# Two graph-attention layers on one core: the second layer's mask and key term made by one VectorE operation in place of two on POOL

## The chip, the cores and the metric

One NeuronCore of a Trainium2 chip runs the whole kernel. The metric is the device time of one execution in microseconds (us); each version has several runs, of which the median counts. The engines are TensorE (PE, with its weight loads PEld), VectorE (DVE), ScalarE (ACT), GpSimd (POOL) and SyncE (SP), which issues the transfers.

## What is computed

Four graph layers, each followed by a residual and a layer normalisation, over x of 8 batches x 1024 nodes x 64 channels and a 0/1 adjacency of 8 x 1024 x 1024 (int32). The change is in the second layer. Cut to what matters, with the first beside it:

```python
# layer 0
h = relu(fa[:, :, None, :] + fb[:, None, :, :])
att = einsum('bijo,o->bij', h, W2)
att = softmax(att + where(adj > 0, 0.0, -1e22), axis=-1)
# layer 1
vu = edge_attr @ U2;  iv = edge_attr @ W2
lr = leaky_relu(vu[:, :, None, :] + iv[:, None, :, :], 0.2)
scores = einsum('bijc,c->bij', lr, yita[:, 0])
alpha = softmax(where(edge_adj > 0, scores, -1e12), axis=2)
agg = act(einsum('bij,bjc->bic', alpha, edge_attr))
emb = act((agg + (1 + beta) * edge_attr) @ linW.T + linb)
```

A leaky relu is written as 0.2 z + 0.8 relu(z). The part 0.2 z splits into a term of the query, which the softmax takes out, and a term of the key, one number for each column j. That is the key term (TB) which is added to the mask.

## The kernel before, in words

`additive_layers` (L36) runs both of the first two layers in one pipeline. A tile is 128 query rows x 1024 keys; eight tiles are a batch, 8 batches a layer, so 128 tiles k = 0 to 127, the last 64 of them in the second layer. Each tile has 16 groups p. A group holds four arrays of hidden units (128 x 1024, float32), relu(B + a), in a ring of six slots. ScalarE makes one or two of the four (`act_share`, L26), VectorE the other two or three by tensor_scalar (`hidden_units`, L335 to L345; ScalarE's at L262 to L271), 38 of 64 in a tile of the second layer and 39 in the first. TensorE weighs them with a selecting matrix (`hidden_group`, L229 to L239), four 32-column quarters of the array side by side, into the scores psS in PSUM; the trace has 16 matmul instructions for a group, 256 for a tile.

Behind the scores comes the softmax, one tile late. VectorE's `masked_min` (L347) adds the mask to the scores and takes the row minimum (the signs are turned) at p = 5 of the next tile, behind hidden group 5. ScalarE takes the exponential at p = 7 (L294). TensorE transposes at p = 4 of its own order (`turn`, L203), the two halves are copied at p = 10 (ScalarE L301, VectorE `copy_high` L356), and TensorE weighs the rows with them a tile later (`weigh`, L216). At fixed places, written out in AHEAD and BEHIND (L68, L69), TensorE does jobs for the next batch (turn_x, queries, keys, and key_rows in the second layer) and for the last one (fold, and turn_u and linear in the second layer). VectorE finishes a batch by `batch_steps` (L411 to L427).

Each engine runs its program in order; nothing is reordered. SP loads adjacency tile k (512 KB) into one of two buffers once mask k - 2 has been made (L107 to L111). POOL makes the mask into one of two buffers (`make_mask`, L121 to L136), as soon as the tile has landed and the masked minimum of tile k - 2 has freed the buffer. In the first layer that is one operation (L128), adj * -1e30 + 1e30. In the second it is that operation (L131) and then, behind a wait for it and in the first tile of a batch for the key rows, an addition of TB (L136). Once in a batch POOL also makes the inverse deviation (L138 to L143). `additive_constants` (L442) scales the selecting matrices and the factor of the key rows once.

After both layers come a column layer (`column_layer`, L944) and a heads' layer (`heads_layer`, L462), which the change doesn't touch.

Of the kernel before, what the change touches and what calls it, by code (L numbers as in the profile page):

```python
# [9 lines left out]
ALU = mybir.AluOpType  # L10
ACT = mybir.ActivationFunctionType

P = 128
C = 64
HALF = 512
NEG = -1.0e30
LOWEST = -3.0e38
EPS = 1e-5
GAT_SLOPE = 0.2
L2_SLOPE = 0.01  # L20

GROUPS = 16
SLOTS = 6
# [12 lines left out]
def additive_layers(nc, adj, X, rest, later, w, buf, small, ident, nb, n):  # L36


    tiles = n // P
    G = 2 * nb  # L40
    K = G * tiles
    B2, A2, xT, uT, hidden = buf["B2"], buf["A2"], buf["xT"], buf["uT"], buf["hidden"]
    adj_in, mask, Z, PT, OT, y = buf["adj_in"], buf["mask"], buf["Z"], buf["PT"], buf["OT"], buf["y"]
    TB = buf["TB"]
# [38 lines left out]
    done = lambda *job: place[job] + 1  # L83
    halves = [slice(C * h, C * h + C) for h in range(2)]

    with ExitStack() as ctx:
        sem = lambda s: ctx.enter_context(nc.semaphore("a" + s))
        psS = [ctx.enter_context(nc.psum_tensor(f"apsS{i}", [P, n], F32)) for i in range(2)]
# [3 lines left out]
        adj_loaded = [sem(f"adj_loaded{i}") for i in range(2)]  # L92
        later_loaded = sem("later_loaded")
        rest_loaded, mask_ready, min_ready, probs_ready = sem("rest_loaded"), sem("mask_ready"), sem("min_ready"), sem("probs_ready")
        hid_dve, hid_act, hid_used = sem("hid_dve"), sem("hid_act"), sem("hid_used")
        turned, copied_low, copied_high = sem("turned"), sem("copied_low"), sem("copied_high")
        weighed, o_out = sem("weighed"), sem("o_out")
        aux_made, aux_out, mask_made = sem("aux_made"), sem("aux_out"), sem("mask_made")
        inverted, leaky, u_ready, lin_leaky = sem("inverted"), sem("leaky"), sem("u_ready"), sem("lin_leaky")
        y_ready, stats_ready, var_ready, eps_added, rstd_ready, centred, x_written = (  # L100
            sem("y_ready"), sem("stats_ready"), sem("var_ready"), sem("eps_added"), sem("rstd_ready"),
# [3 lines left out]
        @block.sync  # L105
        def _(sp):
            for k in range(K):  # L107
                if k >= 2:
                    sp.wait_ge(mask_ready, k - 1)
                m = k % (nb * tiles)  # L110
                sp.dma_start(adj_in[:, k % 2, :], adj[m * P:(m + 1) * P, :]).then_inc(adj_loaded[k % 2], 16)  # L111
                if k == 1:
                    sp.dma_start(*rest).then_inc(rest_loaded, 16)
                if k == 4:
                    for dst, src in later:
                        sp.dma_start(dst, src).then_inc(later_loaded, 16)
            sp.wait_ge(later_loaded, 16 * len(later))

        @block.gpsimd
        def _(gp):  # L120
            def make_mask(k):  # L121
                gp.wait_ge(adj_loaded[k % 2], 16 * (k // 2 + 1))
                if k >= 2:
                    gp.wait_ge(min_ready, k - 1)
                gp.nop(nofuse=True)
                m, row = k - nb * tiles, k // tiles % 2
                if m < 0:
                    gp.tensor_scalar(mask[:, k % 2, :], adj_in[:, k % 2, :], NEG, -NEG, ALU.mult,  # L128
                                     ALU.add).then_inc(mask_ready, 1)
                    return  # L130
                gp.tensor_scalar(mask[:, k % 2, :], adj_in[:, k % 2, :], NEG, -NEG, ALU.mult,  # L131
                                 ALU.add).then_inc(mask_made, 1)
                if m % tiles == 0:
                    gp.wait_ge(aux_out, done("key_rows", k // tiles))
                gp.wait_ge(mask_made, m + 1)
                gp.tensor_tensor(mask[:, k % 2, :], mask[:, k % 2, :], TB[:, row, :], ALU.add).then_inc(mask_ready, 1)  # L136

            def inverse_deviation(g):  # L138
                gp.wait_ge(var_ready, g + 1)
                gp.nop(nofuse=True)  # L140
                gp.tensor_scalar(vare, mv[:, :, 1], EPS, 1.0, ALU.add, ALU.mult).then_inc(eps_added, 1)
                gp.wait_ge(eps_added, g + 1)
                gp.tensor_tensor(rstd, vare, halfc, ALU.pow).then_inc(rstd_ready, 1)  # L143

            for k in range(K):
                g, j = divmod(k, tiles)
                make_mask(k)
                if g >= 1 and j == (3 if g - 1 < nb else 5):
                    inverse_deviation(g - 1)
            inverse_deviation(G - 1)  # L150
# [183 lines left out]
        def _(dve):  # L334
            def hidden_units(k, p):  # L335
                g, j = divmod(k, tiles)
                if j == 0 and p == 0:
                    dve.wait_ge(aux_out, done("keys", g))
                if k * GROUPS + p >= SLOTS:
                    dve.wait_ge(hid_used, k * GROUPS + p - SLOTS + 1)  # L340
                for q in range(4):
                    if q not in act_share(g // nb, p):
                        pair = j * (P // 2) + GROUPS * q + p
                        dve.tensor_scalar(hidden[:, (k * GROUPS + p) % SLOTS, q, :], B2[:, g % 2, :],  # L344
                                          A2[:, g % 2, pair:pair + 1], 0.0, ALU.add, ALU.max).then_inc(hid_dve, 1)  # L345

            def masked_min(k):  # L347
                dve.wait_ge(hid_used, (k + 1) * GROUPS)
                dve.wait_ge(mask_ready, k + 1)
                if k >= 1:  # L350
                    dve.wait_ge(turned, 2 * k)
                dve.nop(nofuse=True)
                dve.tensor_tensor_reduce(out=Z, in0=psS[k % 2][:, :], in1=mask[:, k % 2, :], scale=1.0, scalar=-LOWEST,  # L353
                                         op0=ALU.add, op1=ALU.min, accum_out=lowest(k)).then_inc(min_ready, 1)

            def copy_high(k):  # L356
                dve.wait_ge(turned, 2 * k + 2)
                if k >= 1:
                    dve.wait_ge(weighed, k)
                dve.tensor_copy(PT[:, HALF:n], psT[:, HALF:n]).then_inc(copied_high, 1)  # L360
# [50 lines left out]
            def batch_steps(g, j, p):  # L411
                if (j, p) == (2, 10):
                    scale(g)
                if g < nb:
                    if (j, p) == (2, 14):
                        add_rows(g)
                    if (j, p) == (4, 13):
                        normalise(g)
                else:
                    if (j, p) == (2, 14):  # L420
                        leaky_rows(g)
                    if (j, p) == (4, 3):
                        linear_out(g)
                    if (j, p) == (4, 14):
                        add_rows(g)
                    if (j, p) == (6, 13):
                        normalise(g)  # L427

            for k in range(K + tiles):
                g, j = divmod(k, tiles)  # L430
                for p in range(GROUPS):
                    if k < K:
                        hidden_units(k, p)
                    if 1 <= k < K + 1 and p == SLOTS - 1:
                        masked_min(k - 1)
                    if 1 <= k < K + 1 and p == 10:
                        copy_high(k - 1)
                    if g >= 1:
                        batch_steps(g - 1, j, p)


def additive_constants(nc, w, ycol):  # L442

    with ExitStack() as ctx:
        block = ctx.enter_context(nc.Block())

        @block.vector
        def _(dve):
            dve.tensor_scalar(w["sel"][0], w["sel"][0], -1.0, None, ALU.mult)
            dve.tensor_scalar(w["sel"][1], w["sel"][1], GAT_SLOPE - 1.0, None, ALU.mult)  # L450
            dve.tensor_scalar(w["u"], ycol.to_broadcast([P, P]), -GAT_SLOPE, None, ALU.mult)
            dve.tensor_scalar(w["beta1"], w["beta1"], 1.0, None, ALU.add)
            dve.tensor_tensor(w["fold"], w["ident"][:, 0:C], w["ident"][:, C:P], ALU.add)

# [362 lines left out]
def build(nc, a, out, nb, n, stages=4):  # L817
    tiles = n // P
    adj = a["adj"]
    with ExitStack() as ctx:  # L820
# [8 lines left out]
        with ExitStack() as gat:  # L829
# [19 lines left out]
            for i, name in enumerate(("L0_gnn_W2", "L1_gnn_yita")):  # L849
# [7 lines left out]
                     lin_b=lin_b[:, :], beta1=beta[:, :], fold=fold[:, :], ident=ident[:, :])  # L857
            additive_constants(nc, w, ycol[:, :])
            additive_layers(nc, adj, X, x_rows(tiles, nb * tiles), later, w, buf, small, ident[:, :], nb, n)
        cur = 0  # L860
        if stages == 2:
# [82 lines left out]
def column_layer(nc, adj, w, w3, raw, later, adj_in3, adj_loaded3, X, XN, buf, small, ident, identb, nb, n):  # L944
# [15 lines left out]
    with ExitStack() as ctx:  # L960
# [283 lines left out]
        def _(act):  # L1244
# [10 lines left out]
            def leaky(k):  # L1255
# [3 lines left out]
                if k >= 8:  # L1259
                    act.wait_ge(weighed, (k - 8) // 2 + 1)  # L1260
                act.activation(Y[:, k % 8, :], U[:, k % 2, :], ACT.Prelu, bias=f1(k),
                               alpha=L2_SLOPE).then_inc(leaky_ready, 1)

# [58 lines left out]
```

## Time and profile before

| | us |
|---|---|
| three runs: median (lowest to highest) | 5681.18 (5678.61 to 5690.53) |
| the profiled execution: its own time | 5678.31 |
| its span, first to last instruction | 5676.5 |
| PE busy | 5440.4 (96%) |
| DVE busy | 5369.9 (95%) |
| ACT busy | 5168.9 (91%) |
| POOL busy | 910.0 (16%) |
| masked minimum of tile 0, of tile 64, of tile 127 at | 56.3, 1989.3, 3921.4 |

Times are of one execution. In the order of time a row gives its start, its length, the engine, the line, the operation, what it writes <- what it reads, and how many instructions of that kind follow each other (x12); in brackets stands the idle time ahead of it and who ended it. A row's length is from the first start to the last end, and the ends of matmuls are modelled, so a distance between two starts says more than a length. Instructions of one engine overlap a little: an operation of 747 ns can follow its like after 662 ns. PEclk is the clock that TensorE was granted, as a part of the full one.

### The profile page before, as it was taken

How to read it: one execution, taken by the hardware profiler on the slowest of the kernel's cores; microseconds unless marked ns; L12 is line 12 of the kernel's file. 1: busy time of each engine (PE TensorE's matmuls, PEld its weight loads, DVE VectorE, ACT ScalarE, POOL GpSimd, SP SyncE). 2: the span in 40 equal slices, each digit the busy share in tenths (PEclk: the TensorE clock that was granted, in tenths of full speed). 3: DMA queues.
4: the chain of work that ended last, by engine and by line, in shares of the span. 5: the costliest groups of instructions: out<-in, count | busy, mean ns of one | idle time of the engine just before them, and what ended most of it. 6: DMA issues, size and time to landing. Idle time of an engine off the chain costs nothing. (4 is left out here: it accounts for less than half of the span.)

```text
span 5676.5 us, 138460 instructions
## 1 busy us (share of the span) xinstructions
PE 5440.4 (96%) x58420; PEld 2185.1 (38%) x58420; DVE 5369.9 (95%) x8069; ACT 5168.9 (91%) x6089; POOL 910.0 (16%) x890
## 2 busy tenths in 40 slices
PE   8999999999999999999999999998879999999998
PEld 2333333333333333333333333333445445455454
DVE  8999999999999999999999999997769999999998
ACT  8999999999999999999999999996868888888887
POOL 0000000000000011111111111111312322222323
PEclk9999999999999999999999999998879999999999
DMA  1000000000000000000000000001511111111100
GB/s 44 20 20 16 20 20 17 20 20 19 17 20 19 17 20 17 20 20 16 20 16 19 20 16 20 18 18 46 167 57 33 33 33 31 31 33 33 34 29 15
DMA packets 144973, 156.56 MB, mean 28 GB/s; under 512 B 52263, under 2 KB 119591, under 8 KB 144359
## 3 DMA queue, kind: packets, MB, share of 16 engines
q1 hardware_dynamic: 143398, 147.56, 9.0%
q8 instruction: 468, 7.67, 0.6%
q14 instruction: 147, 1.20, 0.1%
q10 hardware_dynamic: 960, 0.13, 0.0%
HBM read 137.18 MB, written 2.10 MB: 25 GB/s over the span
## 5 line engine op out<-in xcount | busy, mean ns | idle before, releaser
L344 DVE TENSOR_SCALAR a_hidden<-a_B,a_A 128x1024 f32<-128x1024 f32 x4928 | 3547.3, 795 | 65.5 <-PE apsS L235 52.8
L270 ACT ACTIVATE a_hidden<-a_B,a_A 128x1024 f32<-128x1024 f32 x3264 | 3479.5, 1139 | 142.5 <-PE apsS L235 138.4
L235 PE MATMUL apsS<-a_hidden,a_w_sel 128*32 128x512 f32 x32768 | 3556.7, 593 | 8.8 <-DVE a_hidden L344 8.6
L235 PEld LDWEIGHTS apsS<-a_hidden,a_w_sel 128*32 128x32 f32 x32768 | 1046.0, 110 | 2407.0 <-issue 2051.0
L627 PE MATMUL m3S<-xT,Q 64*128 64x512 f32 x2048 | 597.3, 658 | 133.8 <-ACT x_even L671 90.3
L643 PE MATMUL m3O<-ZT,Xr 32*64 32x256 f32 x16384 | 578.8, 414 | 4.3 <-DVE ZT L720 4.3
L671 ACT ACTIVATE x_even<-m3S,bias 128x512 f32<-128x512 f32 x684 | 434.3, 689 | 142.7 <-PE m3S L627 120.5
L643 PEld LDWEIGHTS m3O<-ZT,Xr 32*64 32x64 f32 x16384 | 359.6, 142 | 318.4 <-issue 219.6
L720 DVE STREAM_TRANSPOSE ZT<-x_even 128x1024 f32<-128x1024 f32 x342 | 421.5, 1236 | 54.9 <-ACT x_even L680 50.5
L711 DVE CUSTOM_DVE_ANT_0 x_even<-x_even,mask 128x1024 f32<-128x1024 f32 x342 | 440.4, 1322 | 6.2 <-ACT x_even L671 5.9
L680 ACT ACTIVATE x_even<-x_even,low 128x1024 f32<-128x1024 f32 x342 | 394.0, 1152 | 0.0
L128 POOL TENSOR_SCALAR a_mask<-a_adj_in 128x1024 f32<-128x1024 int32 x64 | 90.3, 1411 | 1649.3 <-DVE small L353 1428.2
L131 POOL TENSOR_SCALAR a_mask<-a_adj_in 128x1024 f32<-128x1024 int32 x64 | 90.8, 1419 | 1537.0 <-issue 1537.0
L627 PEld LDWEIGHTS m3S<-xT,Q 64*128 64x128 f32 x2048 | 162.1, 190 | 334.4 <-ACT x_even L671 174.2
L671 ACT ACTIVATE Z<-m3S,bias 128x512 f32<-128x512 f32 x340 | 215.9, 689 | 62.0 <-PE m3S L627 50.7
L720 DVE STREAM_TRANSPOSE ZT<-Z 128x1024 f32<-128x1024 f32 x170 | 210.1, 1236 | 26.5 <-ACT Z L680 24.4
L711 DVE CUSTOM_DVE_ANT_0 Z<-Z,mask 128x1024 f32<-128x1024 f32 x170 | 219.1, 1323 | 0.1
L680 ACT ACTIVATE Z<-Z,low 128x1024 f32<-128x1024 f32 x170 | 195.9, 1152 | 0.0
L299 ACT ACTIVATE a_Z<-a_Z,small 128x1024 f32<-128x1024 f32 x128 | 145.5, 1137 | 40.8 <-DVE small L353 40.8
L136 POOL TENSOR_TENSOR a_mask<-a_mask,a_TB 128x1024 f32<-128x1024 f32 x64 | 172.2, 2690 | 5.9
L353 DVE CUSTOM_DVE_ANT_0 a_Z<-apsS,a_mask 128x1024 f32<-128x1024 f32 x128 | 156.1, 1220 | 5.3 <-PE apsS L235 5.3
L212 PE MATMUL apsT<-ident,a_Z 128*128 128x128 f32 x1024 | 139.8, 279 | 1.8 <-ACT a_Z L299 1.8
(156 smaller groups left out, 2949.0 us busy)
## 6 DMA issues: line engine op xcount, KB each, us to landing
a_adj_in<-adj SPq DMA_DIRECT2D x128, 512.0 KB, 3.6
adj_in<-adj SPq DMA_DIRECT2D x128, 512.0 KB, 4.0
Xr<-x_odd SPq DMA_DIRECT2D x128, 64.0 KB, 2.6
out<-yn SPq DMA_DIRECT2D x64, 32.0 KB, 1.5
x_even<-x SPq DMA_DIRECT2D x1, 256.0 KB, 2.8
wqT<-L_wqT SPq DMA_DIRECT2D x1, 130.0 KB, 4.3
wkT<-L_wkT SPq DMA_DIRECT2D x1, 130.0 KB, 4.4
wvT<-L_wvT SPq DMA_DIRECT2D x1, 130.0 KB, 4.5
```

Source lines behind the costliest of these rows:

```text
L136: gp.tensor_tensor(mask[:, k % 2, :], mask[:, k % 2, :], TB[:, row, :], ALU.add).then_inc(mask_ready, 1)
L235: last = pe.matmul(psS[k % 2][32 * q:32 * q + 32, h * HALF:(h + 1) * HALF], w["sel"][layer][:, 30 - 2 * p:62 - 2 * p], hidden[:, (k * GROU ...
L270: act.activation(hidden[:, (k * GROUPS + p) % SLOTS, q, :], B2[:, g % 2, :], ACT.Relu, bias=A2[:, g % 2, pair:pair + 1]).then_inc(hid_act, 1)
L299: act.activation(Z, Z, ACT.Exp, bias=lowest(k), scale=-1.0, accum_out=den[:, g % 2, j:j + 1]).then_inc(probs_ready, 1)
L344: dve.tensor_scalar(hidden[:, (k * GROUPS + p) % SLOTS, q, :], B2[:, g % 2, :], A2[:, g % 2, pair:pair + 1], 0.0, ALU.add, ALU.max).then_i ...
L353: dve.tensor_tensor_reduce(out=Z, in0=psS[k % 2][:, :], in1=mask[:, k % 2, :], scale=1.0, scalar=-LOWEST, op0=ALU.add, op1=ALU.min, accum_ ...
L627: last = pe.matmul(psS[(at + e) % 3][:, :], Q[rows, t % 2, h, :], xT[rows, b % 2, half * HALF:(half + 1) * HALF], start=True, stop=True)
L643: last = pe.matmul(psO[C * e:C * e + C, a, 0:32 * HEADS], Xr[rows, b % 2, at * C:(at + 1) * C], ZT[rows, m % 3, at, :], start=step == 0, s ...
L671: act.activation(Z(k, e)[:, half * HALF:(half + 1) * HALF], psS[(4 * k + 2 * half + e) % 3][:, :], ACT.Prelu, bias=bias[:, b % 2, head:hea ...
L680: act.activation(Z(k, e), Z(k, e), ACT.Exp, bias=low[:, k % 4, e:e + 1], scale=-1.0, accum_out=den[:, m % 8, 2 * h + e:2 * h + e + 1]).the ...
L711: dve.tensor_tensor_reduce(out=Z(k, e), in0=Z(k, e), in1=mask[:, m % 2, :], scale=1.0, scalar=-LOWEST, op0=ALU.add, op1=ALU.min, accum_out ...
L720: dve.transpose(ZT[:, m % 3, :, at:at + 32], Z(k, e).rearrange("p (b i) -> p b i", i=32)).then_inc(turned, 1)
```

## The change

In the second layer POOL makes no masks any more. VectorE makes them, one operation a tile behind hidden group 8 of the same tile: (adj == 0) + TB, 1 where there is no edge and 0 where there is one, plus the key term. For the 1 to mask, scores and key term are held at 2^-64 of their size: the constants of the second layer's selecting matrix and of the key rows are divided by 2^64, and the masked minimum multiplies by 2^64 in that layer. The semaphore mask_made goes. Masks of the first layer stay as they are on POOL.

```diff
@@ -18,6 +18,7 @@
 EPS = 1e-5
 GAT_SLOPE = 0.2
 L2_SLOPE = 0.01
+UNIT = 2.0 ** 64
 
 GROUPS = 16
 SLOTS = 6
@@ -95,7 +96,7 @@
         hid_dve, hid_act, hid_used = sem("hid_dve"), sem("hid_act"), sem("hid_used")
         turned, copied_low, copied_high = sem("turned"), sem("copied_low"), sem("copied_high")
         weighed, o_out = sem("weighed"), sem("o_out")
-        aux_made, aux_out, mask_made = sem("aux_made"), sem("aux_out"), sem("mask_made")
+        aux_made, aux_out = sem("aux_made"), sem("aux_out")
         inverted, leaky, u_ready, lin_leaky = sem("inverted"), sem("leaky"), sem("u_ready"), sem("lin_leaky")
         y_ready, stats_ready, var_ready, eps_added, rstd_ready, centred, x_written = (
             sem("y_ready"), sem("stats_ready"), sem("var_ready"), sem("eps_added"), sem("rstd_ready"),
@@ -123,17 +124,7 @@
                 if k >= 2:
                     gp.wait_ge(min_ready, k - 1)
                 gp.nop(nofuse=True)
-                m, row = k - nb * tiles, k // tiles % 2
-                if m < 0:
-                    gp.tensor_scalar(mask[:, k % 2, :], adj_in[:, k % 2, :], NEG, -NEG, ALU.mult,
-                                     ALU.add).then_inc(mask_ready, 1)
-                    return
-                gp.tensor_scalar(mask[:, k % 2, :], adj_in[:, k % 2, :], NEG, -NEG, ALU.mult,
-                                 ALU.add).then_inc(mask_made, 1)
-                if m % tiles == 0:
-                    gp.wait_ge(aux_out, done("key_rows", k // tiles))
-                gp.wait_ge(mask_made, m + 1)
-                gp.tensor_tensor(mask[:, k % 2, :], mask[:, k % 2, :], TB[:, row, :], ALU.add).then_inc(mask_ready, 1)
+                gp.tensor_scalar(mask[:, k % 2, :], adj_in[:, k % 2, :], NEG, -NEG, ALU.mult, ALU.add).then_inc(mask_ready, 1)
 
             def inverse_deviation(g):
                 gp.wait_ge(var_ready, g + 1)
@@ -144,7 +135,8 @@
 
             for k in range(K):
                 g, j = divmod(k, tiles)
-                make_mask(k)
+                if g < nb:
+                    make_mask(k)
                 if g >= 1 and j == (3 if g - 1 < nb else 5):
                     inverse_deviation(g - 1)
             inverse_deviation(G - 1)
@@ -344,13 +336,21 @@
                         dve.tensor_scalar(hidden[:, (k * GROUPS + p) % SLOTS, q, :], B2[:, g % 2, :],
                                           A2[:, g % 2, pair:pair + 1], 0.0, ALU.add, ALU.max).then_inc(hid_dve, 1)
 
+            def mask_and_keys(k):
+                dve.wait_ge(adj_loaded[k % 2], 16 * (k // 2 + 1))
+                if k % tiles == 0:
+                    dve.wait_ge(aux_out, done("key_rows", k // tiles))
+                dve.scalar_tensor_tensor(out=mask[:, k % 2, :], in0=adj_in[:, k % 2, :], scalar=0.0,
+                                         in1=TB[:, k // tiles % 2, :], op0=ALU.is_equal, op1=ALU.add).then_inc(mask_ready, 1)
+
             def masked_min(k):
                 dve.wait_ge(hid_used, (k + 1) * GROUPS)
                 dve.wait_ge(mask_ready, k + 1)
                 if k >= 1:
                     dve.wait_ge(turned, 2 * k)
                 dve.nop(nofuse=True)
-                dve.tensor_tensor_reduce(out=Z, in0=psS[k % 2][:, :], in1=mask[:, k % 2, :], scale=1.0, scalar=-LOWEST,
+                dve.tensor_tensor_reduce(out=Z, in0=psS[k % 2][:, :], in1=mask[:, k % 2, :],
+                                         scale=UNIT if k >= nb * tiles else 1.0, scalar=-LOWEST,
                                          op0=ALU.add, op1=ALU.min, accum_out=lowest(k)).then_inc(min_ready, 1)
 
             def copy_high(k):
@@ -433,6 +433,8 @@
                         hidden_units(k, p)
                     if 1 <= k < K + 1 and p == SLOTS - 1:
                         masked_min(k - 1)
+                    if nb * tiles <= k < K and p == 8:
+                        mask_and_keys(k)
                     if 1 <= k < K + 1 and p == 10:
                         copy_high(k - 1)
                     if g >= 1:
@@ -447,8 +449,8 @@
         @block.vector
         def _(dve):
             dve.tensor_scalar(w["sel"][0], w["sel"][0], -1.0, None, ALU.mult)
-            dve.tensor_scalar(w["sel"][1], w["sel"][1], GAT_SLOPE - 1.0, None, ALU.mult)
-            dve.tensor_scalar(w["u"], ycol.to_broadcast([P, P]), -GAT_SLOPE, None, ALU.mult)
+            dve.tensor_scalar(w["sel"][1], w["sel"][1], (GAT_SLOPE - 1.0) / UNIT, None, ALU.mult)
+            dve.tensor_scalar(w["u"], ycol.to_broadcast([P, P]), -GAT_SLOPE / UNIT, None, ALU.mult)
             dve.tensor_scalar(w["beta1"], w["beta1"], 1.0, None, ALU.add)
             dve.tensor_tensor(w["fold"], w["ident"][:, 0:C], w["ident"][:, C:P], ALU.add)
 
```

## Rows read from the trace of the kernel before

**Rows 1.** The page: its first line.

```profile
span 5676.5 us, 138460 instructions
```

**Rows 2.** Stretches: a batch of each layer; start:end and length, then busy us by engine.

```profile
1420.71:1662.62 241.91, 241.91 (x2288) 82.39 (x2285) 234.40 (x358) 229.60 (x230) 14.47 (x10) 1.00 0.06 19
2915.37:3161.42 246.05, 245.51 (x2324) 84.07 (x2320) 245.77 (x354) 235.97 (x240) 35.92 (x19) 1.00 0.06 18
```

**Rows 3.** Order of time, PE, first layer.

```profile
1420.71 1.09 PE L225 MATMUL apsO<-a_PT,x_even 128*64 128x128 f32 x16
...
1422.76 27.67 PE L235 MATMUL apsS<-a_hidden,a_w_sel 128*32 128x512 f32 x256
1450.36 1.09 PE L225 MATMUL apsO<-a_PT,x_even 128*64 128x128 f32 x16
...
1542.28 1.09 PE L225 MATMUL apsO<-a_PT,x_even 128*64 128x128 f32 x16
...
1573.67 1.09 PE L225 MATMUL apsO<-a_PT,x_even 128*64 128x128 f32 x16
```

**Rows 4.** Order of time, PE, second layer.

```profile
2917.42 1.92 PE L235 MATMUL apsS<-a_hidden,a_w_sel 128*32 128x512 f32 x16
2919.88 25.96 PE L235 MATMUL apsS<-a_hidden,a_w_sel 128*32 128x512 f32 x240 [0.54 <-DVE a_hidden L344]
...
3026.75 13.94 PE L235 MATMUL apsS<-a_hidden,a_w_sel 128*32 128x512 f32 x128
```

**Rows 5.** Waits, 1989 to 3921 us: engine, line, releaser: us in total, times, longest.

```profile
PE apsS L235 <- DVE a_hidden L344: 5.3, 8, 1.5
```

**Rows 6.** Order of time, DVE, first layer, behind a masked minimum.

```profile
1444.66 8.82 DVE L344 TENSOR_SCALAR a_hidden<-a_B,a_A 128x1024 f32<-128x1024 f32 x12
```

**Rows 7.** Order of time, DVE, second layer.

```profile
2543.14 1.22 DVE L353 CUSTOM_DVE_ANT_0 a_Z<-apsS,a_mask 128x1024 f32<-128x1024 f32 x1
...
2544.29 10.96 DVE L344 TENSOR_SCALAR a_hidden<-a_B,a_A 128x1024 f32<-128x1024 f32 x12
...
2555.77 14.65 DVE L344 TENSOR_SCALAR a_hidden<-a_B,a_A 128x1024 f32<-128x1024 f32 x22
2570.34 0.68 DVE L395 TENSOR_TENSOR a_y<-apsT,a_lin_b 128x512 f32<-128x512 f32 x1
...
2596.06 9.33 DVE L344 TENSOR_SCALAR a_hidden<-a_B,a_A 128x1024 f32<-128x1024 f32 x14
```

**Rows 8.** Order of time, POOL, second layer.

```profile
2544.52 1.42 POOL L131 TENSOR_SCALAR a_mask<-a_adj_in 128x1024 f32<-128x1024 int32 x1 [27.86 <-issue]
2546.03 2.71 POOL L136 TENSOR_TENSOR a_mask<-a_mask,a_TB 128x1024 f32<-128x1024 f32 x1
...
2596.91 2.56 POOL L143 TENSOR_TENSOR a_rstd<-a_vare,small 128x8 f32<-128x8 f32 x1
```

**Rows 9.** Groups by line, 100 to 3900 us: busy us, mean ns of one.

```profile
L387 DVE SCALAR_TENSOR_TENSOR a_y<-a_y 128x512 f32<-128x512 f32 x7 | 4.8, 684 | 0.0
```

**Rows 10.** DMA issues: KB each, median us from issue to landing.

```profile
a_adj_in<-adj SPq DMA_DIRECT2D x128, 512.0 KB, 3.6
```

**Rows 11.** Order of time, PE, second layer, weighings from 2423 to 3900 us.

```profile
2423.79 1.09 PE L225 MATMUL apsO<-a_PT,x_odd 128*64 128x128 f32 x16
...
3653.82 1.09 PE L225 MATMUL apsO<-a_PT,x_odd 128*64 128x128 f32 x16
...
3775.32 1.09 PE L225 MATMUL apsO<-a_PT,x_odd 128*64 128x128 f32 x16
...
3807.17 1.09 PE L225 MATMUL apsO<-a_PT,x_odd 128*64 128x128 f32 x16
...
3900.05 1.09 PE L225 MATMUL apsO<-a_PT,x_odd 128*64 128x128 f32 x16
```

**Rows 12.** Stretch in the heads' layer: busy us by engine, then PEclk, DMA share, GB/s.

```profile
4500.00:5000.00 500.00, 456.50 (x6992) 250.00 (x6992) 468.75 (x645) 436.81 (x726) 143.84 (x197) 0.95 0.11 31
```

## The prediction

> **What bounds the kernel now.** I read the span, then one batch of each additive layer engine by engine, then TensorE's order of time, then VectorE's and GpSimd's. The profiled execution spans 5676.5 us [rows 1]; its own time is 5678.3 us, and the median of the three runs shown is 5681.2 us, 2.9 us more. Terms are worked out against the 5678.3 us, and what they save is taken off the median.
>
> A batch of eight tiles takes 241.91 us in the first additive layer and 246.05 us in the second [rows 2]. In the first TensorE is busy in all of it and VectorE in 234.40 us. In the second VectorE is busy in 245.77 us, TensorE in 245.51 us and ScalarE in 235.97 us: two engines lie within 0.3 us of one another. Which one gives the time decides what the change is worth, so TensorE's floor comes first.
>
> In the first layer a tile with no job for a projection or a finished batch takes 1450.36 - 1420.71 = 29.65 us from one weighing to the next, and its 256 matmuls of hidden units stand in one run of 27.67 us [rows 3], 1.73 us for each group of 16. Nothing holds TensorE there at the full granted clock. In the second layer the run is the same for eight groups (13.94 us for 128), but once in a batch it breaks: 16 matmuls start at 2917.42 and the next group at 2919.88, 2.46 us later instead of 1.73, with VectorE's hidden units as the releaser [rows 4]. That is 0.73 us lost in a batch, so TensorE's own batch is 246.05 - 0.73 = 245.32 us. The waits of the whole layer agree in kind: TensorE waited for VectorE's hidden units 8 times, 5.3 us in view, at most 1.5 [rows 5]. (The view starts to count an idle stretch at the modelled end of a matmul, so the distance of starts gives more than the wait.)
>
> Why VectorE is that late shows in one tile of each layer. In the first, the 12 hidden units behind the masked minimum take 8.82 us [rows 6]. In the second they take 10.96 us [rows 7]. Undisturbed ones follow each other every (2570.34 - 2555.77) / 22 = 0.662 us, so twelve would take 12 x 0.662 + 0.08 = 8.03 us: the first layer loses 0.79 us, the second 2.93 us. In that stretch POOL makes the mask: 1.42 us, then 2.71 us for the key term [rows 8]. So VectorE stands still for about 71% of POOL's 4.13 us.
>
> **The change part by part.**
> *POOL's two operations go.* In 64 tiles VectorE gets back 2.93 us each, 23.4 us a batch.
> *One VectorE operation comes.* The trace of before shows no scalar_tensor_tensor of 1024 elements and none that reads int32. Nearest is the same instruction on 512 elements, 684 ns [rows 9]; the masked minimum, which also reads two 1024-element inputs, lasts 1.22 us and occupies 2544.29 - 2543.14 = 1.15 us [rows 7]. From below, the price can't be under the 0.68 us of half its size; from above I take POOL's two-input add over the same tiles, 2.71 us [rows 8]. I take 1.15 us, the row with its number of elements, engine and inputs: 9.2 us a batch.
> *Sum for VectorE:* 246.05 - 23.4 + 9.2 = 231.8 us a batch against TensorE's 245.32. At the upper end of the price, 2.71 us, it is 246.05 - 23.4 + 21.7 = 244.3, still below TensorE. VectorE therefore stops being the bound at either end.
> *Place of the operation.* POOL's hold lies right behind the masked minimum, ahead of group 6, which is the group TensorE is seen to wait for. The new operation stands behind group 8. From group 6 on VectorE is 2.93 us earlier in each tile, from group 9 on still 2.93 - 1.15 = 1.78 us, and that adds up tile by tile until it has filled the ring of six slots. At no point is it later than before. Queued behind the new operation are group 9 and the half copy at p = 10; their reader, TensorE, is held by neither, since VectorE is ahead.
> *Its waits.* The adjacency tile lands 3.6 us after its issue [rows 10]. SP now issues it once VectorE has made the mask of two tiles earlier, some 59 us before its use, where before POOL freed it about a tile earlier still; the cover is 55 us. The key rows are copied two thirds of a batch ahead. Both cost nothing. The mask buffer is freed by the masked minimum on the same engine, so its wait disappears.
> *SP's loads, the reader of the mask, ScalarE's copy of the key rows.* The masks come a tile later than POOL made them; the masked minimum reads them 13 groups later, 22 us. Nothing.
> *Constants.* The two factors divided by 2^64 and the scale of the minimum are immediates of instructions that exist already: nothing.
> *POOL's other work* (variance to inverse deviation, once a batch) stays. Here the Trainium skill speaks against a light view of it: SBUF — State Buffer, section "Who interferes with whom", has a VectorE instruction with two SBUF inputs, or in its two-port mode, and a GpSimd instruction exclude one another for their whole length. The trace beside it: a power operation of 2.56 us on POOL starts at 2596.91, within 14 hidden units that take 9.33 us, which is 14 x 0.662 + 0.06 [rows 7, 8]. So those cost VectorE nothing here. By that rule up to 2.6 us a batch would be lost on VectorE, which the 13.5 us between it and TensorE would take in.
>
> **The sum.** From the weighing at 2423.79 to that at 3653.82 there are five batches, 1230.03 us, against 5 x 245.32 = 1226.6: 3.4 us of waits. The last eight tiles, 3653.82 to 3900.05, take 246.23 us [rows 11]. They hold no projections, so TensorE has less to do while VectorE has as much. Their floor: eight tiles of 29.65 (237.2), the fold's 1573.67 - 1542.28 - 29.65 = 1.74 [rows 3], and the turn and the linear map of the last batch, 3807.17 - 3775.32 - 29.65 = 2.20 [rows 11]: 241.1 us. There 5.1 us were lost. Ahead of 2423.79 VectorE was still living on its lead, at most 0.2 us. Together 3.4 + 5.1 + 0.1 = 8.6 us. With VectorE 13.5 us a batch under TensorE, as in the first layer (7.5 us there, and no wait), I expect all of it back. The time is 5678.3 - 8.6 = 5669.7 for an execution like the profiled one, or 5681.2 - 8.6 = 5672.6 us as a median. That is 0.15%; about 0.2%, or 11.4 us, is what a measurement of this kernel can tell from no change.
>
> **The rivals.**
> *VectorE alone is the bound (3%).* Then the saving is 64 x 1.78 = 114 us and the time 5567 us. For it: VectorE is busy in 245.77 of 246.05 us. Against it: runs of matmuls as tight as in the first layer, with 0.73 us missing in a batch.
> *The waits stay (5%).* The new operation stands ahead of group 9 and could make TensorE wait there as it did at group 6; gain 0 to 3 us, 5678 to 5681 us. Against it: the account above, in which VectorE is earlier everywhere. The same time would come if POOL's hold weren't what delays VectorE.
> *The later layers take it back (7%, of which 4% slower).* The heads' layer runs at a mean granted clock of 0.95 [rows 12], between full and half level by turns. It starts 8.6 us earlier, and its half-clock stretches fall on other matmuls. A mean clock lower by 0.01 costs 0.01 / 0.95 x (5676.5 - 3921.4) = 18 us over what follows the last masked minimum of these two layers, net 9 us slower: 5690 us. It ends as slower by over 0.2% from a loss of 20 us on. For it: the same kernel ran from 5678.6 to 5690.5 us. Against it: the inputs and the order of that layer are as before. The opposite sign is as likely, and takes the gain past 11.4 us.
> *The operation is slow on int32.* VectorE passes its old load only above 2.93 us for one. At 4.3 us, over any row here, a batch would be 246.05 - 23.4 + 34.4 = 257.1, 88 us slower over eight. Under 1%, in the 4%.
>
> **How the numbers follow.** The forecast, waits gone and the rest alike, holds 85%. Its saving of 8.6 us lies 2.8 us from the bound, and the three runs shown spread over 12 us, so a part of it reads as faster. Faster by over 0.2%: 25% (3 from the first rival, 3 from the clock's good side, 19 from the forecast's scatter). Within: 71%. Slower: 4%. The range: below, 8.6 us more than the saving worked out, or 5664; above, a saving of nothing with the median as before, 5681. The price of the operation moves neither end, as both its ends leave TensorE the bound.
>
> **What would show it.** After: a batch of the second layer of 245.3 us, VectorE busy about 233 us in it and idle for TensorE, no idle stretch of TensorE behind hidden units; 12 hidden units behind the minimum in 8.0 us; the new operation at 1.22 us, occupying 1.15; the last eight tiles at 241.1 us; the first layer unchanged at 241.91. The step is wrong if the batch stays at 246, or falls below 245.2, or if the new operation is longer than 2.9 us.

## The result, and the profile after

The changed kernel takes 5672.9 us (median of 16 runs, 5669.0 to 5678.4) against 5682.2 us for the kernel before (16 runs, 5675.1 to 5690.5): a ratio of 0.9984, with a 95% interval of 0.9977 to 0.9990. That is 9.3 us less, 8.6 us forecast. The profiled execution took 5674.1 us. Executions that took over 1.5% longer than the fastest of the same kernel are left out of all that follows: one of 6373 us with one more operation a tile, and one of 10963 us of the kernel before.

First the line that answers to [rows 1] and, below it, VectorE's operations on the mask: times are the shortest, median and longest in ns, then the first and the last start in us.

```profile
span 5672.2 us, 138332 instructions
```

```profile
L352 DVE CUSTOM_DVE_ANT_0 a_Z<-apsS,a_mask x128: 1204/1216/1224, 56.3 to 3912.4; 128x1024 f32<-128x1024 f32 x128
L343 DVE SCALAR_TENSOR_TENSOR a_mask<-a_adj_in,a_TB x64: 1204/1216/1227, 1963.3 to 3890.2; 128x1024 f32<-128x1024 int32 x64
```

The masked minimum of tile 64, which opens the second layer:

```profile
1988.96 1.22 DVE L352 CUSTOM_DVE_ANT_0 a_Z<-apsS,a_mask 128x1024 f32<-128x1024 f32 x1
```

The new operation lasts 1216 ns. From the minimum of tile 64 to that of tile 127 it is 3912.4 - 1989.0 = 1923.4 us, where it was 3921.4 - 1989.3 = 1932.1: 8.6 us less. The minimum of tile 64 itself comes 0.4 us earlier, in the layer that the change leaves alone; it came at 1988.8 to 1990.1 us in the profiles, so this is scatter. The span, though, is only 4.3 us shorter. What follows that minimum took 5672.2 - 3912.4 = 1759.8 us here and 5676.5 - 3921.4 = 1755.1 us in the profile of before. Whether those 4.6 us were taken back by the change or are scatter is a question for the experiments.

One batch of the second layer, from one masked minimum to the one eight tiles later, in the columns of [rows 2] (length, then busy us of PE, PEld, DVE, ACT, POOL):

```profile
2722.68:2967.99 245.31, 245.31 (x2324) 84.31 (x2320) 234.98 (x363) 236.62 (x240) 3.08 (x2) 1.00 0.06 19
```

TensorE is busy in all of it, as in the first layer. VectorE is busy in 235.0 us and not in 245.8, POOL in 3.1 and not in 35.9. The batch takes 245.31 us, the floor of 245.32 that was worked out from [rows 2, 4].

VectorE's order of time in one tile answers to [rows 7]:

```profile
2540.80 1.21 DVE L352 CUSTOM_DVE_ANT_0 a_Z<-apsS,a_mask 128x1024 f32<-128x1024 f32 x1
2541.95 0.08 DVE L352 DVE_READ_ACCUMULATOR2_ANT small<- 128x1 f32 x1
2541.95 4.72 DVE L336 TENSOR_SCALAR a_hidden<-a_B,a_A 128x1024 f32<-128x1024 f32 x7
2546.59 1.22 DVE L343 SCALAR_TENSOR_TENSOR a_mask<-a_adj_in,a_TB 128x1024 f32<-128x1024 int32 x1
2547.72 3.40 DVE L336 TENSOR_SCALAR a_hidden<-a_B,a_A 128x1024 f32<-128x1024 f32 x5
2551.04 0.68 DVE L360 COPY a_PT<-apsT 128x512 f32<-128x512 f32 x1
2552.98 1.42 DVE L336 TENSOR_SCALAR a_hidden<-a_B,a_A 128x1024 f32<-128x1024 f32 x2 [1.26 <-PE apsS L227]
2554.70 12.38 DVE L336 TENSOR_SCALAR a_hidden<-a_B,a_A 128x1024 f32<-128x1024 f32 x18 [0.30 <-PE apsS L227]
```

Seven hidden units behind the minimum take 4.72 us, five more behind the new operation 3.40: 8.12 us with one pipeline's end more, where twelve took 10.96. The new operation occupies 2547.72 - 2546.59 = 1.13 us. Behind the copy VectorE now stands idle for 1.26 and then 0.30 us, both times for TensorE: it has caught up with the ring of slots. In [rows 7] there is no idle time at all.

TensorE's weighings over the last eight tiles answer to [rows 11], and the run of 256 matmuls to [rows 4]:

```profile
2914.03 1.09 PE L217 MATMUL apsO<-a_PT,x_odd 128*64 128x128 f32 x16
2915.05 1.09 PE L204 MATMUL apsT<-ident,a_Z 128*128 128x128 f32 x8
2916.07 27.67 PE L227 MATMUL apsS<-a_hidden,a_w_sel 128*32 128x512 f32 x256
...
3649.95 1.09 PE L217 MATMUL apsO<-a_PT,x_odd 128*64 128x128 f32 x16
...
3891.09 1.09 PE L217 MATMUL apsO<-a_PT,x_odd 128*64 128x128 f32 x16
```

```profile
2423.41 1.09 PE L217 MATMUL apsO<-a_PT,x_odd 128*64 128x128 f32 x16
```

The run that [rows 4] shows broken behind its first 16 matmuls is whole, 27.67 us. The last eight tiles take 3891.09 - 3649.95 = 241.14 us in place of 246.23, and the five batches ahead of them 3649.95 - 2423.41 = 1226.5 us in place of 1230.0. The waits of TensorE for hidden units of VectorE [rows 5] are gone from the second layer's list.

### The profile page after: what moved, and what is told of

Read it like the earlier page. It is cut to its first block and busy times, and to the rows that moved or that the text cites. A ratio compares the mean times of both kernels' runs of the same rounds, so it can differ in the third digit from the quotient of the medians.

```text
span 5672.2 us, 138332 instructions
## 1 busy us (share of the span) xinstructions
PE 5443.2 (96%) x58420; PEld 2191.4 (39%) x58420; DVE 5282.4 (93%) x8133; ACT 5173.5 (91%) x6089; POOL 640.4 (11%) x762
## 5 line engine op out<-in xcount | busy, mean ns | idle before, releaser
L336 DVE TENSOR_SCALAR a_hidden<-a_B,a_A 128x1024 f32<-128x1024 f32 x4928 | 3388.2, 756 | 140.0 <-PE apsS L227 121.2
L127 POOL TENSOR_SCALAR a_mask<-a_adj_in 128x1024 f32<-128x1024 int32 x64 | 90.5, 1414 | 1648.8 <-DVE small L352 1400.2
L615 PEld LDWEIGHTS m3A<-Wvp,OT 128*128 128x128 f32 x1024 | 119.1, 191 | 49.0 <-issue 49.0
```

What stands on the lines that cost most here:

```text
L615: last = pe.matmul(psA[:, h * C:(h + 1) * C], OT[:, h, :], w["Wvp"][:, h, :], start=True, stop=True)
```

## The experiments

Each ran beside the kernel before on the same chip. Ratios are to it. Where a batch is given, it is the one from the masked minimum of tile 88 to that of tile 96.

**Without POOL's addition.** The second layer's scores lack their key term in this kernel.

```diff
                 if k >= 2:
                     gp.wait_ge(min_ready, k - 1)
                 gp.nop(nofuse=True)
-                m, row = k - nb * tiles, k // tiles % 2
...
-                gp.tensor_tensor(mask[:, k % 2, :], mask[:, k % 2, :], TB[:, row, :], ALU.add).then_inc(mask_ready, 1)
+                gp.tensor_scalar(mask[:, k % 2, :], adj_in[:, k % 2, :], NEG, -NEG, ALU.mult,
+                                 ALU.add).then_inc(mask_ready, 1)
```

> The kernel before without POOL's addition of the key term (so the second layer's scores lack that term); POOL's mask of 1.42 us stays. Theory (VectorE held for 2.93 us a tile, 0.79 of it by the mask, and TensorE's floor at 245.3 us a batch): VectorE's load falls by 8 x 2.14 = 17.1 to 228.9 us a batch, so a batch takes 245.3 us, the last masked minimum comes at 3912.4 as in the changed kernel, 9 us before 3921.4, and the time is 9 us under the kernel before. Rival (VectorE's load alone sets the time): 17.1 us a batch, 137 us less in all. Rival (the gain of the change came from elsewhere, not from POOL's hold): 3921.4 and no change.

Measured: 5675.0 us, ratio 0.9987 (0.9978 to 0.9996). The first line of the page, the batch and the masked minima:

```profile
span 5678.6 us, 138388 instructions
```

```profile
2722.49:2967.80 245.31, 245.31 (x2324) 84.31 (x2320) 232.46 (x355) 236.59 (x240) 14.47 (x10) 1.00 0.06 19
```

```profile
L344 DVE CUSTOM_DVE_ANT_0 a_Z<-apsS,a_mask x128: 1210/1218/1232, 56.3 to 3912.2; 128x1024 f32<-128x1024 f32 x128
```

The batch is at TensorE's floor and the last minimum at 3912.2 us, as in the changed kernel. Taking off the addition alone gives the whole gain, and here too TensorE has no wait for VectorE's hidden units left in the second layer. VectorE's load as the only bound is out: 17 us a batch less of it gave 0.7. The stretch behind that minimum took 5678.6 - 3912.2 = 1766.4 us here, in later layers that are the same as before.

**POOL's hold moved, not removed.** The kernel before, with one wait more in the second layer:

```diff
                 if k >= 2:
                     gp.wait_ge(min_ready, k - 1)
+                if k >= nb * tiles:
+                    gp.wait_ge(hid_dve, dve_until(k - 1, 8))
                 gp.nop(nofuse=True)
```

> The kernel before with both POOL operations kept, but started in the second layer only when VectorE has made hidden group 8, so that the hold of 2.93 us no longer stands ahead of group 6. Theory (it is VectorE's sum that counts, 246.05 us a batch): batch 246.0 to 246.1 us, last masked minimum at 3920 to 3922, time within 2 us of the kernel before; TensorE now waits at a later group than 6. Rival (only the place of the hold mattered, since TensorE was seen waiting at group 6): the waits go, last masked minimum at 3912 to 3914, 8 us less.

Measured: 5671.2 us, ratio 0.9984 (0.9975 to 0.9993). It is as fast as the changed kernel, with both POOL operations in it, and my expectation failed. Taken alone this speaks for the rival, that only the place counted. The order of time says more; POOL's rows of a tile, then VectorE's around them, then the batch:

```profile
2916.72 3.97 POOL L133 TENSOR_SCALAR a_mask<-a_adj_in 128x1024 f32<-128x1024 int32 x1 [23.82 <-DVE a_hidden L346]
2920.84 2.64 POOL L138 TENSOR_TENSOR a_mask<-a_mask,a_TB 128x1024 f32<-128x1024 f32 x1
```

```profile
2911.74 8.04 DVE L346 TENSOR_SCALAR a_hidden<-a_B,a_A 128x1024 f32<-128x1024 f32 x12
2919.69 0.69 DVE L362 COPY a_PT<-apsT 128x512 f32<-128x512 f32 x1
2920.29 19.64 DVE L346 TENSOR_SCALAR a_hidden<-a_B,a_A 128x1024 f32<-128x1024 f32 x26
```

```profile
2723.80:2969.10 245.30, 245.30 (x2324) 84.31 (x2320) 242.15 (x354) 236.66 (x240) 51.51 (x18) 1.00 0.06 19
```

Compare with [rows 7, 8]. POOL's first operation starts within a train of hidden units and lasts 3.97 us, not 1.42: now POOL is the one that stands. The twelve hidden units take 8.04 us, undisturbed. Its end at 2920.69 comes 1.00 us behind 2919.69, when VectorE starts the copy out of PSUM. In the kernel before it ends at 2544.52 + 1.42 = 2545.94, 0.99 us behind the start of the second hidden unit (2544.29 + 0.66 = 2544.95), the one that is then held up. So its work proper seems to take 1.0 us, and here 0.6 us of that lie under the copy. The 26 hidden units behind it take 19.64 us, where 26 x 0.662 + 0.08 = 17.3 were due: a hold of 2.3 us instead of 2.93.

Not every tile is like this one. The operation's shortest, median and longest times (ns) over the 64 tiles, then a tile with a short one:

```profile
L133 POOL TENSOR_SCALAR a_mask<-a_adj_in x64: 1979/3968/3992, 1934.5 to 3863.9; 128x1024 f32<-128x1024 int32 x64
```

```profile
2547.13 1.98 POOL L133 TENSOR_SCALAR a_mask<-a_adj_in 128x1024 f32<-128x1024 int32 x1 [27.84 <-DVE a_hidden L346]
2542.15 10.95 DVE L346 TENSOR_SCALAR a_hidden<-a_B,a_A 128x1024 f32<-128x1024 f32 x12
```

In 15 of the 64 tiles it lasts 1.98 us. In each of these VectorE stood idle for some 0.06 us within it, waiting for TensorE, and in the tile shown the twelve hidden units take 10.95 us again, as in the kernel before. Added up from the distances of VectorE's starts, the holds in the batch below come to 18.8 us, where the same batch of the kernel before has 23.4. So the move also made the hold smaller, by some 4.5 us a batch: VectorE's load came down to some 241.5 us, under the floor, and its busy time is 242.2 us. The experiment changed place and sum at once. A cleaner one was needed.

**The same load, elsewhere.** The changed kernel with VectorE's own work in the size of the old hold, behind group 8:

```diff
+                dve.scalar_tensor_tensor(out=spare[:, 0, :], in0=adj_in[:, k % 2, :], scalar=0.0,
+                                         in1=TB[:, k // tiles % 2, :], op0=ALU.is_equal, op1=ALU.add)
+                dve.tensor_scalar(spare[:, 1, :], TB[:, k // tiles % 2, :], 1.0, None, ALU.mult)
                 dve.scalar_tensor_tensor(out=mask[:, k % 2, :], in0=adj_in[:, k % 2, :], scalar=0.0,
```

> The changed kernel with POOL's old hold replaced by work of VectorE's own behind group 8: one more scalar_tensor_tensor (1.14 us) and one tensor_scalar (0.66 us) a tile into spare buffers. VectorE's sum is then 231.8 + 8 x 1.80 = 246.2 us a batch, that of the kernel before (246.05), with nothing ahead of group 6. Theory (the sum counts): batch 246.1 to 246.3 us, second layer 1932 to 1934 us from its first masked minimum to its last instead of 1923.5, time within 3 us of the kernel before. Rival (the place ahead of group 6 counted): batch 245.3, 1923.5 us, 9 us under the kernel before.

Measured: 5678.5 us, ratio 0.9996 (0.9987 to 1.0005). The median is 5.3 us under that of the kernel before beside it, not within the 3 us expected; the interval of the ratio reaches from 7 us less to 3 us more, and the trace has to decide.

```profile
1990.03 1.22 DVE L355 CUSTOM_DVE_ANT_0 a_Z<-apsS,a_mask 128x1024 f32<-128x1024 f32 x1
...
2949.22 1.21 DVE L343 SCALAR_TENSOR_TENSOR a_spare<-a_adj_in,a_TB 128x1024 f32<-128x1024 int32 x1
2950.36 0.67 DVE L345 TENSOR_SCALAR a_spare<-a_TB 128x1024 f32<-128x1024 f32 x1
2950.96 1.21 DVE L346 SCALAR_TENSOR_TENSOR a_mask<-a_adj_in,a_TB 128x1024 f32<-128x1024 int32 x1
```

```profile
2727.49:2973.24 245.75, 245.69 (x2328) 84.00 (x2323) 245.47 (x379) 235.68 (x240) 3.09 (x2) 1.00 0.06 19
```

```profile
L355 DVE CUSTOM_DVE_ANT_0 a_Z<-apsS,a_mask x128: 1205/1215/1229, 56.6 to 3920.0; 128x1024 f32<-128x1024 f32 x128
```

The tensor_scalar occupied 2950.96 - 2950.36 = 0.60 us and not the 0.66 that I had put in, so the load is 231.8 + 8 x 1.74 = 245.7 us a batch. The batch takes 245.75. From tile 64's minimum, at 1990.0 us, to the last it is 1929.9 us, 2.1 us short of the 1932 expected and 6.5 us more than in the changed kernel. A load 0.3 us a batch under that of the kernel before accounts for some 2.4 of that shortfall. With nothing of it ahead of group 6, most of the loss is there again: VectorE's sum decides, not the place of the hold.

**More load, step by step.** The changed kernel with one and with two more of the new operations a tile:

```diff
+                dve.scalar_tensor_tensor(out=spare[:, 0, :], in0=adj_in[:, k % 2, :], scalar=0.0,
+                                         in1=TB[:, k // tiles % 2, :], op0=ALU.is_equal, op1=ALU.add)
```

> The changed kernel with one more scalar_tensor_tensor a tile in the second layer, into a spare buffer. Theory: VectorE 231.8 + 9.1 = 240.9 us a batch, 4.4 under TensorE's 245.3: a batch stays at 245.3 us, the second layer at 1923.5 (at most 1 us more, from the last batch, where TensorE's floor is 4 us lower), and the time is that of the changed kernel, 8 to 10 us under the kernel before. Rival (VectorE's work costs in proportion, TensorE's floor is no floor): 64 x 1.14 = 73 us more than the changed kernel.

> The changed kernel with two more scalar_tensor_tensor operations a tile in the second layer, into a spare buffer. Theory (VectorE at 231.8 us a batch, TensorE's floor at 245.3, so 13.5 us of room): three operations make 231.8 + 2 x 9.1 = 250.0 us a batch, 4.7 more than the floor, so the batch takes 250 us, and the whole 38 to 48 us more than the changed kernel (the last batch, where TensorE has 4 us less to do, gives the rest): some 5711 to 5721 us, 30 to 38 over the kernel before. Rival (more room than that, since VectorE overlaps): under 20 us more. Rival (no room): 64 x 2 x 1.14 = 146 us more.

Measured: with one more 5674.9 us (9 runs), ratio 0.9983 (0.9974 to 0.9992); with two more 5711.9 us (5 runs), ratio 1.0050 (1.0037 to 1.0062). The batch with one more, and with two more:

```profile
2723.21:2968.51 245.30, 245.30 (x2328) 84.31 (x2320) 241.91 (x370) 236.62 (x240) 3.09 (x2) 1.00 0.06 19
```

```profile
2736.91:2986.92 250.01, 247.96 (x2324) 83.33 (x2320) 249.74 (x378) 235.99 (x240) 3.09 (x2) 1.00 0.06 18
```

The first 73 us of extra work cost nothing, the next 73 cost 37. With two more, TensorE is no longer busy throughout and VectorE is. The edge lies between 240.9 and 250.0 us a batch, where TensorE's 245.3 had been worked out.

**POOL's work put back.** The changed kernel with two POOL operations of the old size on spare buffers:

```diff
+            def hold(k):
+                gp.wait_ge(min_ready, k - 1)
...
+                gp.tensor_scalar(spare[:, 1, :], spare[:, 0, :], NEG, -NEG, ALU.mult, ALU.add).then_inc(held, 1)
+                gp.wait_ge(held, 2 * (k - nb * tiles) + 2)
+                gp.tensor_tensor(spare[:, 1, :], spare[:, 1, :], spare[:, 0, :], ALU.add).then_inc(held, 1)
```

> The changed kernel, with POOL doing two operations of the old size a tile in the second layer beside it, on spare buffers nobody else reads, released as the old masks were (by the masked minimum). Theory (these two hold VectorE for 2.93 us a tile): VectorE 231.8 + 23.4 = 255.2 us a batch, over TensorE's 245.3, so a batch takes 255 us, the second layer some 79 us more than in the changed kernel (37.7 were measured for 250.0 us a batch, and 5.2 x 8 more), about 5752 us. Rival (POOL's work on other buffers costs VectorE nothing; the old mask's price lay in its buffers or waits): 5673 us.

Measured: 5751.5 us (4 runs, 5747.6 to 5757.3), ratio 1.0116 (1.0101 to 1.0131), against 5752 expected. That it came so close is in part luck: the second layer took 1999.4 us from its first masked minimum to its last, 75.9 us more than in the changed kernel, where some 79 were expected.

```profile
2752.26:3007.39 255.13, 249.99 (x2328) 82.04 (x2320) 254.85 (x362) 235.93 (x240) 35.76 (x18) 1.00 0.06 18
```

```profile
2946.57 7.63 DVE L348 TENSOR_SCALAR a_hidden<-a_B,a_A 128x1024 f32<-128x1024 f32 x7
```

```profile
2946.84 1.38 POOL L140 TENSOR_SCALAR a_spare<-a_spare 128x1024 f32<-128x1024 f32 x1 [28.13 <-DVE small L364]
2948.30 2.70 POOL L142 TENSOR_TENSOR a_spare<-a_spare 128x1024 f32<-128x1024 f32 x1
```

Seven hidden units take 7.63 us where 4.72 were enough in the changed kernel, 2.91 us more, though no other engine reads what POOL writes or waits for it. The price lies in POOL's running, not in the mask's buffers or in waits for it.

**The new operation beside POOL's.** The same with `p == SLOTS - 1` for `p == 8`, the new operation directly behind the masked minimum:

> As the one before, with the new VectorE operation directly behind the masked minimum, so that POOL's first operation starts beside it instead of beside hidden units. If an operation of VectorE with two inputs in SBUF keeps POOL out as long as it runs, POOL only starts later and holds the hidden units behind it as before: 255 us a batch, 5752 us. If it doesn't, POOL's first operation passes under it and its hold of 0.79 us a tile is saved: 248.9 us a batch, about 5702 us.

Measured: 5749.1 us (4 runs), ratio 1.0113 (1.0099 to 1.0127); the batch takes 3007.91 - 2752.78 = 255.13 us.

```profile
2947.08 1.22 DVE L355 SCALAR_TENSOR_TENSOR a_mask<-a_adj_in,a_TB 128x1024 f32<-128x1024 int32 x1
2948.21 10.95 DVE L348 TENSOR_SCALAR a_hidden<-a_B,a_A 128x1024 f32<-128x1024 f32 x12
```

```profile
2947.35 1.86 POOL L140 TENSOR_SCALAR a_spare<-a_spare 128x1024 f32<-128x1024 f32 x1 [27.66 <-DVE small L364]
```

POOL's first operation starts 0.27 us into the new one and lasts 1.86 us, while the new one keeps its 1.22 us. In the run above it started 0.27 us into a hidden unit and lasted 1.38. The 0.48 us between them are what the new operation occupies (1.13 us) more than a hidden unit (0.66), and POOL's end, at 2949.21, again comes 1.00 us behind the start of VectorE's next one. Behind it the twelve hidden units lose the same 2.9 us (10.95 against 8.03). The Trainium skill, SBUF — State Buffer, "Who interferes with whom", says that a VectorE instruction with two SBUF inputs and a GpSimd instruction that reads SBUF exclude each other; the trace agrees, POOL being the one kept out here.

**The place of the new operation alone**, in the changed kernel:

```diff
-                    if nb * tiles <= k < K and p == 8:
+                    if nb * tiles <= k < K and p == SLOTS - 1:
```

> The changed kernel with the new operation directly behind the masked minimum, ahead of hidden group 6, in place of behind group 8. Theory (place is worth nothing while VectorE is 13 us a batch under TensorE): last masked minimum at 3912.4 +- 0.5, time within 1 us of the changed kernel, 8 to 10 under the kernel before. Rival (the place at group 8 is what took the waits away): TensorE waits again at group 6, with 1.15 us where POOL's hold was 2.93; 3914 to 3917, a gain of 4 to 7 only.

Measured: 5673.7 us, ratio 0.9984 (0.9976 to 0.9993). The batch is at the floor again:

```profile
2723.72:2969.03 245.31, 245.31 (x2324) 84.31 (x2320) 235.02 (x363) 236.59 (x240) 3.09 (x2) 1.00 0.06 19
```

Its last minimum came at 3913.5 us, 1.1 us late where I had given 0.5; the one of tile 64 was already at 1990.0, 1.0 us late, in the layer where the two kernels do the same. From there on it is 1923.5 us, as in the changed kernel.

**The first layer's masks on VectorE as well.**

```diff
-                if g < nb:
-                    make_mask(k)
...
+                if k < nb * tiles:
+                    dve.tensor_scalar(mask[:, k % 2, :], adj_in[:, k % 2, :], NEG, -NEG, ALU.mult,
+                                      ALU.add).then_inc(mask_ready, 1)
+                    return
```

> The changed kernel with the first layer's masks on VectorE too, one tensor_scalar behind group 8, so that POOL makes none in either layer. Theory: in the first layer VectorE gets back 0.79 us a tile and gives about 0.66; TensorE sets the time there already, so a batch stays at 241.91 us, the masked minimum of tile 64 at 1989 to 1990, and the time is that of the changed kernel within 2 us. Rival (POOL's hold costs something in the first layer too, as its operations stand ahead of group 6): a batch under 241.9 us and up to 8 us less.

Measured: 5674.1 us, ratio 0.9984 (0.9975 to 0.9993). The first two lines are two weighings eight tiles apart, the third the stretch of the first of [rows 2] in this run; then the operation:

```profile
1420.58 1.09 PE L215 MATMUL apsO<-a_PT,x_even 128*64 128x128 f32 x16
...
1662.49 1.09 PE L215 MATMUL apsO<-a_PT,x_even 128*64 128x128 f32 x16
```

```profile
1420.71:1662.62 241.91, 241.91 (x2286) 82.39 (x2288) 233.23 (x366) 229.60 (x230) 3.09 (x2) 1.00 0.06 19
```

```profile
1449.17 0.70 DVE L340 TENSOR_SCALAR a_mask<-a_adj_in 128x1024 f32<-128x1024 int32 x1
1449.77 3.40 DVE L334 TENSOR_SCALAR a_hidden<-a_B,a_A 128x1024 f32<-128x1024 f32 x5
```

VectorE is relieved by 1.2 us a batch, and the batch stays at 1662.49 - 1420.58 = 241.91 us. POOL's holds cost nothing where VectorE has room.

**The kernel before, profiled again.**

> The kernel before, unchanged. Both theories: the second layer again takes 1932.0 us, to 0.1 us, while the stretch behind the last masked minimum differs from the 1755.1 us profiled first by several us (in the profiles so far, of kernels with the same later layers, it took 1754 to 1766 us). If it comes out within 1 us of 1755.1, that stretch does depend on the change and what it took back (4.6 us in the profile of the changed kernel) was not scatter.

Measured: 5684.3 us, ratio 1.0000 (0.9991 to 1.0009).

```profile
span 5682.5 us, 138460 instructions
```

```profile
L353 DVE CUSTOM_DVE_ANT_0 a_Z<-apsS,a_mask x128: 1204/1214/1226, 56.3 to 3921.0; 128x1024 f32<-128x1024 f32 x128
```

The second layer took 3921.0 - 1988.9 = 1932.1 us again. Behind its last masked minimum the same kernel took 5682.5 - 3921.0 = 1761.5 us, against 1755.1 in its first profile. Over all the profiles this stretch lay between 1754.1 us (the placement above, 5667.6 - 3913.5) and 1766.4. The 4.6 us that the profile of the changed kernel gave back are within that scatter, and the medians, 9.3 us apart, agree with the 8.6 us of the second layer.

The scatter goes with TensorE's granted clock. The two executions with that shortest and that longest stretch, and the mean clock of each as a whole:

```profile
core 0: 5667.6 us, clock 0.976
core 0: 5678.6 us, clock 0.972
```

Up to the last masked minimum the clock is 1.00 in both. Behind it the mean is 0.921 in the first and 0.909 in the second, and these are the highest and the lowest of all the profiles.

## Why the prediction was right

- **TensorE's floor caps the gain.** Forecast: 245.32 us a batch, 241.1 for the last eight tiles, 8.6 us in all. Measured: 245.31, 241.14, and 8.6 us over the second layer. Of the three terms, 3.4 came out at 3.5 (1230.03 - 1226.54) and 5.1 at 5.1. The 0.1 us ahead of 2423.79 was not there: the weighing comes at 2423.41, earlier by the 0.38 us that tile 64 had already. The median of 5672.6 forecast for the 5672.9 measured holds some luck, since the three runs that it started from lay 1.0 us below the 16.
- **POOL's hold of 2.93 us a tile is what VectorE lost.** Shown from both sides: without the addition, which is the larger part of the hold, the waits are gone, and with such operations put back on spare buffers 2.91 us a tile come back and a batch takes the 255 us that this makes.
- **The price of the new operation.** 1.15 us taken from the masked minimum's row, 1.13 measured, 1.22 long. The int32 input did not make it dearer than that row.
- **VectorE's sum stops being the bound.** 231.8 us against 245.3. The load worked out and the batch measured, in us: 231.8 and 245.3 (changed kernel), 240.9 and 245.3, 245.7 and 245.75, 250.0 and 250.0, 255.2 and 255.1. One bend, where it was put. (For the kernel before, 246.05 us, the load was read from the batch itself and tests nothing.) Busy time I had at about 233 us and found 235.0: each idle stretch adds the end of one operation to it, 0.08 us for each of 43 in that batch, by my reading.
- **Place.** The account that VectorE is nowhere later than before held: each of its hidden units in the second layer starts at least 0.37 us earlier than in the first profile of the kernel before. The new operation may stand at group 5 or 8 alike. But what I expected of the moved hold took it as a fixed 2.93 us wherever POOL starts. The run disproved that: its size depends on what VectorE is doing when POOL asks. The prediction had the 2.93 us where POOL starts in the kernel before, and needed no more.
- **The later layers.** They gave scatter of up to 12 us in single executions and no shift that the runs show. The rival's price was too high: 18 us for 0.01 of mean clock, where the two executions above lie 0.012 and 12.3 us apart, so about 10 us for 0.01.

A gain just over 0.2% was not excluded, and the interval of the ratio, 0.9977 to 0.9990, still holds it.

## What to carry to other kernels

When two engines are both busy for over 99% of a stage, find the floor of each one from the distances of its starts before pricing a relief: VectorE got 14 us a batch back here, and the time fell by 0.7 us of them in a full batch, because TensorE was just below. Work on POOL beside back-to-back VectorE operations can be paid by VectorE, whoever reads the result: the mask and its addition were, the inverse deviation was not. It needs taking away only while VectorE is the bound, and a wait that lets POOL start within a train of such operations gave here as much as moving the work.

## What the runs showed of the hardware

- Who stands depends on when POOL asks. Started in the first hidden unit behind a masked minimum, POOL's operations held the following ones for 2.93 us. Started in the middle of a train of them, POOL's 1.42 us operation took 3.97 us and the train lost nothing, until VectorE read PSUM; an idle stretch of VectorE of 0.06 us let it in as well. By the Trainium skill (SBUF — State Buffer, "Who interferes with whom") whoever is first keeps the other out for one instruction. The first case agrees; in the second POOL stood through four more of VectorE's instructions. Why the next hidden unit went ahead of it there, and not in the first case, stays open.
- The hold is not POOL's length: 4.13 us of POOL rows cost 2.93 us, and a power operation of 2.56 us on 8 elements a row cost nothing [rows 7, 8]. That operation, too, can stand. Once in the kernel before it took 9.84 us, while the 16 hidden units around it went through undisturbed, 16 x 0.662 + 0.08 = 10.67, and it ended 0.13 us behind the start of the masked minimum, which reads PSUM:

```profile
3335.08 9.84 POOL L143 TENSOR_TENSOR a_rstd<-a_vare,small 128x8 f32<-128x8 f32 x1
3334.22 10.66 DVE L344 TENSOR_SCALAR a_hidden<-a_B,a_A 128x1024 f32<-128x1024 f32 x16
3344.79 1.22 DVE L353 CUSTOM_DVE_ANT_0 a_Z<-apsS,a_mask 128x1024 f32<-128x1024 f32 x1
```

- An int32 input cost VectorE nothing in a tensor_scalar of 1024 elements: the mask occupied 1449.77 - 1449.17 = 0.60 us, and the float32 one on the spare buffer 0.60 as well. The new operation, 1216 ns, has no float32 twin here; the nearest is the masked minimum, 1216 ns too.
